# A second Relu pass on ScalarE, router logits from packed rounded halves, and an earlier root, in a graph attention and expert kernel

## The chip, the cores and the metric

The kernel runs on one core of one Trainium2 chip. The metric is device time in microseconds. The five engines of the core run their own instruction streams and meet through semaphores: TensorE (PE, with its weight loads listed as PEld), VectorE (DVE), ScalarE (ACT), GpSimd (POOL) and SyncE (SP), which issues most transfers. All rows are from one profiled execution; times in rows are microseconds from the start of its span, unless marked ns.

## The reference

For 32 graphs of 512 nodes with 256 features, in fp32:

```python
xn = layernorm(x)
v = relu(xn @ Wv + bv); q = relu(xn @ Wq + bq); k = relu(xn @ Wk + bk)
scores = q @ k.T                                   # 512 x 512 in each graph
att = softmax(scores * adj - 9e15 * (1 - adj))
x = x + relu((att @ v) @ Wo + bo)
t = layernorm(x)                                   # 16384 tokens
logits = t @ router_w.T                            # 8 experts
p = softmax(logits); the two largest, divided by their sum
x = x + t + sum over the two: weight * (gelu(t @ w1[e] + b1[e]) @ w2[e] + b2[e])
```

## The kernel before

The work has two stages, one block of engine programs each. The first takes the graphs one after the other, does the attention and the routing, and scatters each normalized token's row (with its id and its eight weights) into the DRAM region of each of its two experts. The second walks 71 blocks of 512 rows through the experts. The change is in the first stage.

Precision is kept by halves: a value is cast to a rounded form (`hi`, type F32R) and the rest is subtracted out (`lo`, made by `lo_of`), and a product is three matmuls, hi by hi, hi by lo, lo by hi (`split3`). The router logits alone are plain fp32 products.

The order of the work on every engine is written out by hand, in a function `graph(g, ...)` on each. There is no planner, and an instruction waits in its engine's order. The graph loop is software pipelined: in the program of graph g stand the attention of g, the projections q and k of g + 1, and the routing of g - 1 and g - 2. `u` counts the four tiles of q and k (two each, 128 of 256 features by 512 nodes), each in its own PSUM bank, 4 + u.

- TensorE (lines 942 to 1006): scores, v, transposes of `prob` and of the next graph's `xn`, the sum over v (L978 to L985), the q, k products u = 0 to 2, the transposes of the routing rows of g - 1 (`route_in`, L900, into banks 2 and 3), u = 3, the logits (`route_logitsT`, L907, into bank 2), the output projection `project(g, 0)`, the transposes of the logits (`route_logits`, L913), `project(g, 1)`.
- ScalarE (lines 469 to 508): Exp of the scores, copies of transposed tiles, then `apply2`, which normalizes the routing rows of g - 1 (L430), and then the four Relus of q and k (L454, from the bank into `qk_f`, which is the memory of `prob`) around the two router copies (L513), then the copy of the logits (L517).
- VectorE (lines 704 to 772): masks and maxima of the scores, residual, remainders, the layernorm statistics (`stats2` of g - 1 ends in the variance, L578), then for each u a cast of `qk_f` into `qk_hi` (L594) and a remainder into `qk_lo` (L564), and then `projected` (L785) and `route_choose`.
- GpSimd (lines 380 to 395): eight indirect scatters of the rows of g - 2 (two for each of four tiles of 128 tokens, L370), the root `root("2", g - 1)` (a power, L347, and the product norm_bias, L349, for which `apply2` waits) between the sixth and the seventh, ids, the add of `x1` (`base`, L362), the root of the attention's layernorm, and the mask's negative (L340).

In the trace's rows a view of `room` goes by the name w_hi: the halves of q, k and of the transposed `prob` appear under it, and `prob` stands for `qk_f`.

Of the kernel before, what the change touches and what calls it, by code (L numbers as in the profile page):

```python
# [18 lines left out]
P = 128  # L19
F32 = mybir.dt.float32  # L20
F32R = mybir.dt.float32r
# [12 lines left out]
def build_program(nc, x, adj, wv, bv, wk, bk, wq, bq, wo, bo, router_w, w1, b1, w2, b2, out):  # L34
# [24 lines left out]
    with ExitStack() as whole:  # L59
        def sb(stack, name, shape, dt):  # L60
            return stack.enter_context(nc.sbuf_tensor(name, shape, dt))

        def sem(name):
            return whole.enter_context(nc.semaphore(name))
# [27 lines left out]
        def early(g, n=2):  # L92

            return isinstance(g, int) and g < n
# [7 lines left out]
        with ExitStack() as ph:  # L102
# [3 lines left out]
            bias_qk = sb(ph, "bias_qk", [P, 2, C], F32)  # L106
            bo_rows = sb(ph, "bo_rows", [P, D], F32)
            router_rows = sb(ph, "router_rows", [E, D], F32)
            router_t = sb(ph, "router_t", [P, C, E], F32)
            minus_half = sb(ph, "minus_half", [P, T], F32)  # L110
            id_f = sb(ph, "id_f", [P, T], F32)

# [12 lines left out]
            v_hi = sb(ph, "v_hi", [P, T, D], F32R)  # L125
            v_lo = sb(ph, "v_lo", [P, T, D], F32R)
            prob = sb(ph, "prob", [P, T, N], F32)
            qk_f = prob
            oT_hi = sb(ph, "oT_hi", [P, C, N], F32R)
            oT_lo = sb(ph, "oT_lo", [P, C, N], F32R)  # L130
            y_sb = sb(ph, "y_sb", [P, T, D], F32)
            x1 = sb(ph, "x1", [P, T, D], F32)
            rows = sb(ph, "rows", [P, 2, T, ROW], F32)
            xn2T = sb(ph, "xn2T", [P, C, N], F32)

            neg_max = sb(ph, "neg_max", [P, T], F32)
            row_sum = sb(ph, "row_sum", [P, T], F32)
# [5 lines left out]
            rstd = {n: sb(ph, f"rstd{n}", [P, T], F32) for n in "12"}  # L143
            norm_bias = {n: sb(ph, f"norm_bias{n}", [P, T], F32) for n in "12"}

            logitsT = sb(ph, "logitsT", [E, N], F32)
            logits = sb(ph, "logits", [P, T, E], F32)
            top8 = sb(ph, "top8", [P, T, 8], F32)
            top8_at = sb(ph, "top8_at", [P, T, 8], U32)
# [30 lines left out]
            xnT_hi_ready = sem("xnT_hi_ready")  # L180
            xnT_lo_ready = sem("xnT_lo_ready")
            qk_psum = sem("qk_psum")
            qk_ready = sem("qk_ready")
            qk_hi_ready = sem("qk_hi_ready")
            qk_lo_ready = sem("qk_lo_ready")
            v_psum = sem("v_psum")
# [18 lines left out]
            base_ready = sem("base_ready")  # L205
            base_stored = sem("base_stored")
            xn2T_psum = sem("xn2T_psum")
            xn2T_ready = sem("xn2T_ready")
            logitsT_psum = sem("logitsT_psum")
            logitsT_ready = sem("logitsT_ready")  # L210
            logits_psum = sem("logits_psum")
# [22 lines left out]
            lo_made = sem("lo_made")  # L234
            bias_zeroed = sem("bias_zeroed")
            router_psum = sem("router_psum")
            router_made = sem("router_made")
            pool_step = sem("pool_step")
            rows_zeroed = sem("rows_zeroed")
# [4 lines left out]
            with nc.Block() as block:  # L244
# [56 lines left out]
                def _(pool):  # L301
# [40 lines left out]
                    def root(n, g, read):  # L342

                        wait_apart(pool, var_ready[n], g + 1)
                        if not (isinstance(g, int) and g == 0):
                            pool.wait_ge(read, g)
                        pool.tensor_tensor(rstd[n][:], var_eps[n][:], minus_half[:], ALU.pow).then_inc(root_step[n], 1)  # L347
                        pool.wait_ge(root_step[n], g + 1)
                        pool.tensor_tensor(norm_bias[n][:], neg_mean[n][:], rstd[n][:], ALU.mult).then_inc(rstd_ready[n], 1)  # L349
# [14 lines left out]
                    def scatter(g, q, some=range(T)):  # L364
                        wait_apart(pool, id_ready, g + 1)
                        wait_apart(pool, gates_ready, g + 1)
                        wait_apart(pool, slots_ready, g + 1)
                        for t in some:
                            for k in range(2):
                                pool.indirect_dma_start(  # L370
                                    rows_dram, bass.IndirectOffsetOnAxis(ap=slot[:, q, k, t:t + 1], axis=0),
                                    rows[:, q, t, :], None).then_inc(scattered[q], 16)

                    root("1", 0, xn_ready)
                    neg_of_mask(0)
                    more_constants()
# [3 lines left out]
                    def graph(g, q, pair, first=False, last=False, load_after=True):  # L380

                        if not early(g):
                            scatter(g - 2, 1 - q, range(T - 1))
                        if not first:
                            root("2", g - 1, xn2_ready)
                        if not early(g):
                            scatter(g - 2, 1 - q, range(T - 1, T))
                        if not first:
                            write_ids(g - 1, q, pair)
                            base(g - 1, q)  # L390
                        if load_after:
                            root("1", g + 2, xn_ready)
                        if not last:
                            wait_apart(pool, shift_ready, 4 * g + 4)
                            neg_of_mask(g + 1)
# [17 lines left out]
                def _(act):  # L413
# [35 lines left out]

                    def qk(g, u):  # L450
                        act.wait_ge(qk_psum, 4 * g + u + 1)
                        if not early(g, 1):
                            act.wait_ge(probT_psum, 4 * g)
                        act.activation(qk_f[:, u, :], bank[4 + u][:], ACT.Relu,  # L454
                                       bias=bias_qk[:, u // C, u % C:u % C + 1]).then_inc(qk_ready, 1)

                    apply1(0, True)
                    weights_hi("qkv")
# [51 lines left out]
                    def route_in(g):  # L510
                        for c in range(C):
                            act.wait_ge(xn2T_psum, 2 * g + c + 1)
                            act.copy(xn2T[:, c, :], bank[2 + c][:]).then_inc(xn2T_ready, 1)  # L513

                    def route_logits(g):
                        act.wait_ge(logitsT_psum, g + 1)
                        act.copy(logitsT[:], bank[2][0:E, :]).then_inc(logitsT_ready, 1)  # L517

                    def route_exp(g):
                        act.wait_ge(expo_in, g + 1)  # L520
# [28 lines left out]
                def _(dve):  # L549
# [10 lines left out]
                    def lo_of(dst, src, hi, relu):  # L560

                        if relu:
                            return dve.scalar_tensor_tensor(dst, src, 0.0, hi.bitcast(F32), ALU.max, ALU.subtract)
                        return dve.tensor_tensor(dst, src, hi.bitcast(F32), ALU.subtract)  # L564
# [25 lines left out]
                        lo_of(xnT_lo[:, c, :], bank[2 + c][:], xnT_hi[:, c, :], False).then_inc(xnT_lo_ready, 1)  # L590

                    def qk(g, u):
                        dve.wait_ge(qk_ready, 4 * g + u + 1)
                        dve.tensor_copy(qk_hi[:, u, :], qk_f[:, u, :]).then_inc(qk_hi_ready, 1)  # L594
                        dve.wait_ge(qk_hi_ready, 4 * g + u + 1)
                        lo_of(qk_lo[:, u, :], qk_f[:, u, :], qk_hi[:, u, :], False).then_inc(qk_lo_ready, 1)

                    def wide(ap):
                        return ap.to_broadcast([P, T, E])
# [92 lines left out]
                        xnT(0, c)  # L692
                    weights_lo("o", 4)
                    dve.wait_ge(router_psum, 1)
                    dve.tensor_copy(router_t[:].rearrange("p c e -> p (c e)"), bank[7][:, 0:C * E])
                    biases = bank[7][:, C * E:C * E + C * (E + 2)].rearrange("p (c e) -> p e c", c=C)
                    dve.tensor_copy(b1_all[:], biases[:, 0:E, :])
                    dve.tensor_copy(bias_qk[:], biases[:, E:E + 2, :]).then_inc(router_made, 1)
                    for u in range(2 * C):
                        qk(0, u)  # L700
# [3 lines left out]
                    def graph(g, q, first=False, last=False, load_after=True):  # L704
# [60 lines left out]
                            lo_of(oT_lo[:, c, :], bank[c][:], oT_hi[:, c, :], False).then_inc(o_lo_ready, 1)  # L765
                        if not last:
                            for u in range(2 * C):
                                qk(g + 1, u)
                        projected(g, 0)
                        if not first and not last:  # L770
                            route_choose(g - 1)
                        projected(g, 1)

                    def rest_of_v(g, i):
                        dve.wait_ge(v_hi_ready, 2 * g + i + 1)
# [3 lines left out]
                    def projected(g, i):  # L779

                        dve.wait_ge(inv_ready, g + 1)
                        dve.wait_ge(y_psum, 2 * g + i + 1)
                        for j in range(2):
                            t = 2 * i + j
                            dve.scalar_tensor_tensor(y_sb[:, t, :], bank[i][:, j * D:(j + 1) * D], row_inv[:, t:t + 1],  # L785
                                                     bo_rows[:], ALU.mult, ALU.add).then_inc(y_ready, 1)
# [22 lines left out]
                    def experts(some):  # L809

                        for n in some:
                            dve.wait_ge(experts_hi, n + 1)
                            dve.tensor_tensor(w12_lo[:, n // 2, n % 2, :], w12_lo[:, n // 2, n % 2, :].bitcast(F32),
                                              w12_hi[:, n // 2, n % 2, :].bitcast(F32), ALU.subtract)

                    finish_routing(G - 2, 0)

                    experts(range(0, 9))
                    route_choose(G - 1)
                    finish_routing(G - 1, 1)  # L820

# [49 lines left out]
                def _(pe):  # L871
# [30 lines left out]

                    def route_logitsT(g):

                        pe.wait_ge(xn2T_ready, 2 * g + 2)
                        for c in range(C):
                            i = pe.matmul(bank[2][0:E, :], router_t[:, c, :], xn2T[:, c, :], start=(c == 0), stop=(c == C - 1))  # L907
                        i.then_inc(logitsT_psum, 1)

                    def route_logits(g):  # L910
                        wait_apart(pe, logitsT_ready, g + 1)
                        for t in range(T):
                            i = pe.transpose(bank[3][:, t * E:(t + 1) * E], logitsT[:, t * P:(t + 1) * P], ident[0:E, 0:E])  # L913
                        i.then_inc(logits_psum, 1)

                    def route_ranks(g):
# [434 lines left out]
```

## Time and profile before

| | |
|---|---|
| median of the runs | 1689.1 us (3 runs, 1688.85 to 1689.5) |
| span of the profiled execution | 1688.5 us |
| TensorE busy | 1460.4 us, 86% of the span |
| VectorE busy | 1266.1 us, 75% |
| GpSimd busy | 1004.3 us, 59% |
| ScalarE busy | 864.5 us, 51% |

Busy shares are means over both stages, which have different limits. A matmul's end is modelled, so a busy TensorE is not one at its peak. In a row of the timeline, the number in brackets is the engine's idle time before the instruction and what ended it; a row with "x4" is four instructions in a row merged, and its duration runs from the first start to the last end, so neighbours that overlap show less than the sum of their single times.

### The profile page before, as it was taken

The page shows a single profiled execution, that of the slowest core. Times are in us where ns is not written, and L with a number is a line of the kernel's source. Part 1 is how long each engine was busy: PE and PEld are TensorE (multiplying, and loading weights), DVE is VectorE, ACT ScalarE, POOL GpSimd, SP SyncE. Part 2 cuts the span into 40 slices and gives each one's busy share as a digit, 9 for nine tenths or more (in the row PEclk, how much of TensorE's full clock was granted, in tenths as well). Part 3 has the DMA queues.
Part 4 walks back from the last instruction along what each step waited for, and adds up shares of the span by engine and source line. Part 5 has one row for each costly group of instructions (what it writes and reads, how often), then busy time and mean ns, then how long its engine had stood idle before and what let it go on. Part 6 is the DMA issues. An engine that isn't in the chain of part 4 may idle for free. (4 is left out here: it accounts for less than half of the span.)

```text
span 1688.5 us, 32455 instructions
## 1 busy us (share of the span) xinstructions
PE 1460.4 (86%) x8824; PEld 1208.0 (72%) x8825; DVE 1266.1 (75%) x3692; ACT 864.5 (51%) x1751; POOL 1004.3 (59%) x825
## 2 busy tenths in 40 slices
PE   6999999999999999999999982688888888888880
PEld 5877777777877777877877860677777777777770
DVE  6898898888888888988988977456666666666650
ACT  4555555455455555555554533455556555555540
POOL 3245545546456456455455455167878778787785
PEclk9999999999999999999999996799999999999995
DMA  9433333332333332333333322367778787787764
GB/s 304 154 122 117 117 131 112 113 134 107 113 139 110 107 143 108 123 123 110 135 115 106 123 73 81 100 117 128 135 128 141 133 135 129 128 140 130 134 93 52
DMA packets 138229, 208.69 MB, mean 124 GB/s; under 512 B 12356, under 2 KB 103128, under 8 KB 138072
## 3 DMA queue, kind: packets, MB, share of 16 engines
q0 software_dynamic: 54624, 78.45, 24.4%
q1 hardware_dynamic: 83392, 129.74, 24.1%
q10 hardware_dynamic: 184, 0.15, 0.1%
q8 instruction: 13, 0.21, 0.0%
q14 instruction: 16, 0.13, 0.0%
HBM read 113.10 MB, written 95.19 MB: 123 GB/s over the span
## 5 line engine op out<-in xcount | busy, mean ns | idle before, releaser
L1113 POOL DMA_INDIRECT out_rows<-y,token x284 | 464.0, 1634 | 163.2 <-DVE gate L1208 73.7
L370 POOL DMA_INDIRECT rows_dram<-rows,slot x256 | 253.8, 991 | 436.5 <-DVE slot L673 353.2
L1146 ACT ACTIVATE h_sb<-bank,b_now 128x512 f32<-128x512 f32 x142 | 97.8, 689 | 219.3 <-PE bank L1264 219.3
L1262 PE MATMUL bank<-xT_hi,now 128*128 128x512 f32 x284 | 125.6, 442 | 87.5 <-DVE xT_lo L1213 55.5
L484 ACT ACTIVATE prob<-prob,neg_max 128x512 f32<-128x512 f32 x128 | 92.2, 721 | 154.7 <-DVE neg_max L717 154.6
L1262 PE MATMUL bank<-w_hi,h_hi 128*128 x568 | 163.7, 288 | 1.8 <-issue 1.8
L1263 PE MATMUL bank<-w_lo,h_hi 128*128 x568 | 157.7, 278 | 0.0
L1264 PE MATMUL bank<-w_hi,h_lo 128*128 x568 | 157.6, 277 | 0.0
L564 DVE TENSOR_TENSOR w_hi<-prob,w_hi 128x512 fp32r<-128x512 f32 x128 | 150.9, 1179 | 4.4
L1153 ACT ACTIVATE y<-y,gate 128x256 f32<-128x256 f32 x284 | 121.7, 508 | 42.7 <-DVE y L1198 42.3
L594 DVE CAST w_hi<-prob 128x512 fp32r<-128x512 f32 x128 | 58.8, 459 | 103.4 <-ACT prob L454 103.3
L1198 DVE TENSOR_TENSOR y<-bank,b_all 128x512 f32<-128x512 f32 x142 | 91.4, 686 | 59.9 <-issue 46.4
L1262 PEld LDWEIGHTS bank<-xT_hi,now 128*128 128x128 f32 x284 | 58.1, 205 | 108.1 <-issue 94.9
L1264 PE MATMUL bank<-xT_hi,now 128*128 128x512 f32 x284 | 120.6, 424 | 0.0
L1263 PE MATMUL bank<-xT_lo,now 128*128 128x512 f32 x284 | 120.5, 424 | 0.0
L1207 DVE COPY token<-xrow 128x4 uint32<-128x4 uint32 x71 | 12.1, 171 | 141.3 <-DMA out_rows<-y,token 141.3
L347 POOL TENSOR_TENSOR rstd<-var_eps,minus_half 128x4 f32<-128x4 f32 x64 | 79.7, 1246 | 50.5 <-DVE var_eps L578 49.8
L430 ACT ACTIVATE rows<-x,norm_bias,rstd 128x256 f32<-128x256 f32 x128 | 66.4, 589 | 82.9 <-POOL norm_bias L349 82.9
L1262 PEld LDWEIGHTS bank<-w_hi,h_hi 128*128 128x128 f32 x568 | 107.0, 188 | 2.0 <-issue 2.0
L1263 PEld LDWEIGHTS bank<-w_lo,h_hi 128*128 128x128 f32 x568 | 107.1, 189 | 0.0
L1264 PEld LDWEIGHTS bank<-w_hi,h_lo 128*128 128x128 f32 x568 | 106.7, 188 | 0.0
L876 PE MATMUL bank<-w_hi 128*128 128x512 f32 x256 | 103.2, 403 | 3.9 <-DVE w_hi L564 3.9
(182 smaller groups left out, 4555.8 us busy)
## 6 DMA issues: line engine op xcount, KB each, us to landing
xrow<-rows_dram SPq DMA_DIRECT2D x71, 544.0 KB, 4.2
adj_t<-in_adj SPq DMA_DIRECT2D x32, 1024.0 KB, 5.2
x_norm<-in_x SPq DMA_DIRECT2D x32, 512.0 KB, 3.4
x_res<-in_x SPq DMA_DIRECT2D x32, 512.0 KB, 3.8
out_rows<-x SPq DMA_DIRECT2D x32, 512.0 KB, 2.8
rows_dram<-rows POOLq DMA_DIRECT2D x9, 544.0 KB, 11.4
out_rows<-y,token POOLq DMA_INDIRECT x284
w_lo<-in_L_ffn_w SPq DMA_DIRECT2D x16, 256.0 KB, 5.5
```

The source lines that it names most:

```text
L347: pool.tensor_tensor(rstd[n][:], var_eps[n][:], minus_half[:], ALU.pow).then_inc(root_step[n], 1)
L370: pool.indirect_dma_start(rows_dram, bass.IndirectOffsetOnAxis(ap=slot[:, q, k, t:t + 1], axis=0), rows[:, q, t, :], None).then_inc(scatte ...
L484: act.activation(prob[:, t, :], prob[:, t, :], ACT.Exp, bias=neg_max[:, t:t + 1], scale=-1.0, accum_out=row_sum[:, t:t + 1]).then_inc(prob ...
L564: return dve.tensor_tensor(dst, src, hi.bitcast(F32), ALU.subtract)
L876: pe.matmul(dst, a_hi, b_hi, start=start, stop=False)
L1113: pool.indirect_dma_start(out, bass.IndirectOffsetOnAxis(ap=token[:, s, t:t + 1], axis=0), y[:, s, t, :], None, compute_op=ALU.add).then_i ...
L1146: act.activation(h_sb[:, q, c, :], bank[2 + c][:], ACT.Gelu, bias=b1_now[:, q, c:c + 1]).then_inc(h_ready, 1)
L1153: k = act.activation(y[:, s, t, :], y[:, s, t, :], ACT.Copy, scale=gate[:, s, t:t + 1])
L1198: dve.tensor_tensor(y[:, s, 2 * i:2 * i + 2, :], bank[4 + 2 * (s % 2) + i][:].rearrange("p (t d) -> p t d", t=2), b2_all[:, bass.ds(e, 1), ...
L1262: pe.matmul(dst, a_hi, b_hi, start=start, stop=False)
L1263: pe.matmul(dst, a_hi, b_lo, start=False, stop=False)
L1264: return pe.matmul(dst, a_lo, b_hi, start=False, stop=stop)
```

## The change

The cast of q and k leaves VectorE. ScalarE does the Relu of each bank twice, once into the rounded half `qk_hi` and once back into the bank; VectorE takes the remainder from the bank. `qk_f` is gone. The logits become products of halves: the router's rounded half and its remainder stand beside each other as 16 columns, and two rounded halves of the rows, `xn2T_hi` from ScalarE and `xn2T_lo` from VectorE, go through them, four rounded products instead of two fp32 ones. The 16 rows of sums are added up where the logits are turned, by a matmul with a 16 x 8 matrix `fold` of ones and zeros instead of a transpose. VectorE makes the new remainder `route_in` between u = 2 and u = 3. And GpSimd puts four scatters ahead of the root instead of six.

```diff
-            router_t = sb(ph, "router_t", [P, C, E], F32)
+            router_t = sb(ph, "router_t", [P, C, 2 * E], F32R)
+            fold = sb(ph, "fold", [2 * E, E], F32)
...
-            qk_f = prob
...
-            xn2T = sb(ph, "xn2T", [P, C, N], F32)
+            xn2T_hi = sb(ph, "xn2T_hi", [P, C, N], F32R)
+            xn2T_lo = sb(ph, "xn2T_lo", [P, C, N], F32R)
...
+                    EARLY_TILES = T // 2
...
                         if not early(g):
-                            scatter(g - 2, 1 - q, range(T - 1))
+                            scatter(g - 2, 1 - q, range(EARLY_TILES))
                         if not first:
                             root("2", g - 1, xn2_ready)
                         if not early(g):
-                            scatter(g - 2, 1 - q, range(T - 1, T))
+                            scatter(g - 2, 1 - q, range(EARLY_TILES, T))
...
                     def qk(g, u):
                         act.wait_ge(qk_psum, 4 * g + u + 1)
-                        if not early(g, 1):
-                            act.wait_ge(probT_psum, 4 * g)
-                        act.activation(qk_f[:, u, :], bank[4 + u][:], ACT.Relu,
-                                       bias=bias_qk[:, u // C, u % C:u % C + 1]).then_inc(qk_ready, 1)
+                        bias = bias_qk[:, u // C, u % C:u % C + 1]
+                        act.activation(qk_hi[:, u, :], bank[4 + u][:], ACT.Relu, bias=bias).then_inc(qk_hi_ready, 1)
+                        act.activation(bank[4 + u][:], bank[4 + u][:], ACT.Relu, bias=bias).then_inc(qk_relu, 1)
...
-                            act.copy(xn2T[:, c, :], bank[2 + c][:]).then_inc(xn2T_ready, 1)
+                            act.copy(xn2T_hi[:, c, :], bank[2 + c][:]).then_inc(xn2T_hi_ready, 1)
...
-                        act.copy(logitsT[:], bank[2][0:E, :]).then_inc(logitsT_ready, 1)
+                        act.copy(logitsT[:], bank[2][0:2 * E, :]).then_inc(logitsT_ready, 1)
...
                     def qk(g, u):
-                        dve.wait_ge(qk_ready, 4 * g + u + 1)
-                        dve.tensor_copy(qk_hi[:, u, :], qk_f[:, u, :]).then_inc(qk_hi_ready, 1)
-                        dve.wait_ge(qk_hi_ready, 4 * g + u + 1)
-                        lo_of(qk_lo[:, u, :], qk_f[:, u, :], qk_hi[:, u, :], False).then_inc(qk_lo_ready, 1)
+                        dve.wait_ge(qk_relu, 4 * g + u + 1)
+                        lo_of(qk_lo[:, u, :], bank[4 + u][:], qk_hi[:, u, :], False).then_inc(qk_lo_ready, 1)
+
+                    def route_in(g, c):
+                        dve.wait_ge(xn2T_hi_ready, 2 * g + c + 1)
+                        lo_of(xn2T_lo[:, c, :], bank[2 + c][:], xn2T_hi[:, c, :], False).then_inc(xn2T_lo_ready, 1)
...
-                    dve.tensor_copy(router_t[:].rearrange("p c e -> p (c e)"), bank[7][:, 0:C * E])
+                    router_f = bank[7][:, 0:C * E].rearrange("p (c e) -> p c e", c=C)
+                    dve.tensor_copy(router_t[:, :, 0:E], router_f).then_inc(router_hi_made, 1)
+                    dve.tensor_tensor(fold[:], ident[0:2 * E, 0:E], ident[0:2 * E, E:2 * E], ALU.add)
...
+                    dve.wait_ge(router_hi_made, 1)
+                    lo_of(router_t[:, :, E:2 * E], router_f, router_t[:, :, 0:E], False)
...
                             for u in range(2 * C):
+                                if u == 2 * C - 1 and not first:
+                                    for c in range(C):
+                                        route_in(g - 1, c)
                                 qk(g + 1, u)
                         projected(g, 0)
...
                         projected(g, 1)
+                        if last:
+                            for c in range(C):
+                                route_in(g - 1, c)
...
-                    experts(range(0, 9))
+                    experts(range(0, 6))
+                    for c in range(C):
+                        route_in(G - 1, c)
+                    experts(range(6, 9))
                     route_choose(G - 1)
...
                     def route_logitsT(g):
 
-                        pe.wait_ge(xn2T_ready, 2 * g + 2)
+                        pe.wait_ge(xn2T_hi_ready, 2 * g + 2)
+                        pe.wait_ge(xn2T_lo_ready, 2 * g + 1)
                         for c in range(C):
-                            i = pe.matmul(bank[2][0:E, :], router_t[:, c, :], xn2T[:, c, :], start=(c == 0), stop=(c == C - 1))
+                            pe.matmul(bank[2][0:2 * E, :], router_t[:, c, :], xn2T_hi[:, c, :], start=(c == 0), stop=False)
+                        for c in range(C):
+                            pe.wait_ge(xn2T_lo_ready, 2 * g + c + 1)
+                            i = pe.matmul(bank[2][0:2 * E, :], router_t[:, c, :], xn2T_lo[:, c, :], start=False, stop=(c == C - 1))
                         i.then_inc(logitsT_psum, 1)
...
-                            i = pe.transpose(bank[3][:, t * E:(t + 1) * E], logitsT[:, t * P:(t + 1) * P], ident[0:E, 0:E])
+                            i = pe.matmul(bank[3][:, t * E:(t + 1) * E], logitsT[:, t * P:(t + 1) * P], fold[:], start=True, stop=True)
```

## Rows read from the trace of the kernel before

**Rows 1.** The page: its first line.
```profile
span 1688.5 us, 32455 instructions
```

**Rows 2.** Stretches: busy us (x instructions) by engine, PEclk, DMA share, GB/s.
```profile
193.80:941.00 747.20, 718.97 (x4265) 573.99 (x4264) 647.33 (x2080) 397.31 (x816) 399.93 (x383) 1.00 0.34 120
...
916.00:919.00 3.00, 1.25 (x10) 1.21 (x11) 0.67 (x2) 3.00 (x7) 2.27 (x3) 1.00 0.13 46
```

**Rows 3.** Waits, 130 to 960: us in total, times, longest us.
```profile
PE bank L900 <- ACT rows L430: 30.6, 27, 2.9
...
PEld bank L970 <- ACT prob L484: 6.4, 26, 0.6
```

**Rows 4.** GpSimd in order of time: start us, us, engine line op.
```profile
504.05 0.96 POOL L370 DMA_INDIRECT rows_dram<-rows,slot  x1 [0.30 <-issue]
...
507.56 1.04 POOL L347 TENSOR_TENSOR rstd<-var_eps,minus_half 128x4 f32<-128x4 f32 x1
508.68 0.20 POOL L349 TENSOR_TENSOR norm_bias<-neg_mean,rstd 128x4 f32<-128x4 f32 x1
...
512.91 2.52 POOL L362 TENSOR_TENSOR x<-x,rows 128x1024 f32<-128x1024 f32 x1
...
517.53 2.37 POOL L340 TENSOR_SCALAR neg_mask<-adj_t 128x2048 f32<-128x2048 f32 x1
```

**Rows 5.** ScalarE in order of time, the same graph.
```profile
509.00 2.08 ACT L430 ACTIVATE rows<-x,norm_bias,rstd 128x256 f32<-128x256 f32 x4 [2.51 <-POOL norm_bias L349]
510.98 1.24 ACT L454 ACTIVATE prob<-bank,bias_qk 128x512 f32<-128x512 f32 x2
512.12 1.06 ACT L513 COPY xn2T<-bank 128x512 f32<-128x512 f32 x2
513.07 1.28 ACT L454 ACTIVATE prob<-bank,bias_qk 128x512 f32<-128x512 f32 x2
...
530.82 0.59 ACT L448 CAST xnT_hi<-bank 128x512 fp32r<-128x512 f32 x1 [0.56 <-PE bank L884]
```

**Rows 6.** VectorE in order of time, the same graph.
```profile
504.98 0.17 DVE L578 TENSOR_SCALAR var_eps<-mv 128x4 f32<-128x4 f32 x1
...
512.19 0.69 DVE L564 TENSOR_TENSOR w_hi<-prob,w_hi 128x512 fp32r<-128x512 f32 x1
512.80 0.42 DVE L594 CAST w_hi<-prob 128x512 fp32r<-128x512 f32 x1
513.25 2.73 DVE L564 TENSOR_TENSOR w_hi<-prob,w_hi 128x512 fp32r<-128x512 f32 x1
...
518.03 0.87 DVE L785 SCALAR_TENSOR_TENSOR y_sb<-bank,row_inv,bo_rows 128x256 f32<-128x256 f32 x2
...
530.38 1.28 DVE L564 TENSOR_TENSOR w_hi<-bank,w_hi 128x512 fp32r<-128x512 f32 x2
```

**Rows 7.** TensorE and its weight loads in order of time, the same graph.
```profile
509.44 0.39 PE L877 MATMUL bank<-xnT_lo,wk_hi 128*128 128x512 f32 x1
509.68 0.40 PE L878 MATMUL bank<-xnT_hi,wk_lo 128*128 128x512 f32 x1
511.13 1.09 PE L900 MATMUL bank<-ident,rows 128*128 128x128 f32 x8 [1.05 <-ACT rows L430]
...
513.55 1.88 PE L907 MATMUL bank<-xn2T,router_t 128*8 128x512 f32 x4
...
515.37 0.39 PE L876 MATMUL bank<-wo_hi,oT_hi 128*128 128x256 f32 x1
...
517.00 0.32 PEld L913 LDWEIGHTS bank<-ident,logitsT 8*128 8x128 f32 x4
...
L913 PEld LDWEIGHTS bank<-ident,logitsT x96: 132/137/138, 205.6 to 923.8; 8*128 8x128 f32 x96
```

**Rows 8.** VectorE's last of the first stage, ScalarE's first of the second.
```profile
1051.41 4.42 DVE L813 TENSOR_TENSOR w_lo<-w_lo,w_hi 128x512 fp32r<-128x512 f32 x7
...
1060.50 1.27 ACT L1138 CAST now<-w_hi 128x512 fp32r x2 [22.34 <-PEq L244]
```

More of the change, by code:

```diff
@@ L144, in build_program @@
             norm_bias = {n: sb(ph, f"norm_bias{n}", [P, T], F32) for n in "12"}
-            logitsT = sb(ph, "logitsT", [E, N], F32)
+            logitsT = sb(ph, "logitsT", [2 * E, N], F32)
             logits = sb(ph, "logits", [P, T, E], F32)
@@ L182, in build_program @@
             qk_psum = sem("qk_psum")
-            qk_ready = sem("qk_ready")
+            qk_relu = sem("qk_relu")
             qk_hi_ready = sem("qk_hi_ready")
@@ L207, in build_program @@
             xn2T_psum = sem("xn2T_psum")
-            xn2T_ready = sem("xn2T_ready")
+            xn2T_hi_ready = sem("xn2T_hi_ready")
+            xn2T_lo_ready = sem("xn2T_lo_ready")
             logitsT_psum = sem("logitsT_psum")
@@ L236, in build_program @@
             router_psum = sem("router_psum")
+            router_hi_made = sem("router_hi_made")
             router_made = sem("router_made")
```

## The prediction

> **What bounds the kernel now.** I read the page first: it spans 1688.5 us in one execution [rows 1], and the median of the runs shown is 1689.1, so 0.6 us lie around the span. The sum below is made against 1688.5 and the 0.6 is added back. Then the view by stretches: 24 graphs of the attention stage take 747.2 us, 31.13 us each, with TensorE (PE) busy 719 us of it at a granted clock of 1.00, VectorE (DVE) 647 us, ScalarE (ACT) 397 us and GpSimd (POOL) 400 us [rows 2]. So this stage is near TensorE's limit, and ScalarE has room. The change touches only this stage, the constants ahead of it and the few microseconds between it and the experts.
>
> Next the waits: TensorE loses time at two places. At the transposes of the normalized rows (L900) it waits 30.6 us over 27 graphs for ScalarE, and at the transposes of prob (L970) its weight loads wait 6.4 us over 26, a quarter of a microsecond each [rows 3]. Then I laid one graph out in order of time on each engine. On GpSimd the fourth scatter ends at 505.01, the sixth releases the root at 507.56, and norm_bias follows at 508.68 [rows 4]. ScalarE has sat idle 2.51 us when it starts normalizing at 509.00 [rows 5]; TensorE has done three of four q, k projections by 509.91 (509.68 plus the 0.23 that its neighbours are apart) and starts the transposes only at 511.13 [rows 7]. The second thing to see is VectorE's remainder at 513.25: 2.73 us, where a 0.69 us form of its kind is usual, while GpSimd's add of x1 runs from 512.91 to 515.43 [rows 4, 6].
>
> **The change, part by part.** Times are those of the graph shown.
>
> *Root after four scatters.* The two scatters that move are only reordered: GpSimd issues all eight either way, and the add of x1 stays within a few tenths of 512.91. The fourth scatter ends at 505.01. VectorE's variance is done at 504.98 + 0.17 = 505.15 [rows 6]; I allow 0.19 for the wait, so the root starts at 505.34. Norm_bias starts 1.12 later and ends 0.20 after that, and ScalarE's normalization starts 0.12 behind it (508.88 to 509.00) [rows 4, 5]: 506.78 instead of 509.00, 2.22 us earlier. ScalarE is free by 506.49. TensorE's wait at L900 is gone: the rows are normalized by 508.86, before its third projection ends at 509.91. What is late next is the router path behind it.
>
> *Relu twice.* The four normalizations take 1.98 (509.00 to 510.98). Two Relus take 1.14 (510.98 to 512.12), 0.57 each, and the two router copies 0.95 (512.12 to 513.07), 0.475 each [rows 5]. The order on ScalarE becomes: two Relus for u=0, two for u=1, the two copies, two for u=2, two for u=3. From 506.78: normalized at 508.76, the copies start at 508.76 + 4 x 0.57 = 511.04 (TensorE's transposes, 1.09 at most from 509.91 [rows 7], are done by 511.00), u=2 starts at 511.99, its second Relu at 512.56, done after 0.69 at 513.25. No row shows a Relu from a PSUM bank into the same bank. Its bounds: the copy's 0.475, and 0.57 plus another 0.475 if reading and writing one bank exclude each other; I take 0.57, the form that differs in the destination alone.
>
> *VectorE.* Four casts go, 0.45 each with their gap (512.80 to 513.25). The remainder now reads a bank and one SBUF tile. Does GpSimd's add still hold it up? The nearest row: at 518.03 a VectorE pair of that kind (bank and bo_rows) takes its usual 0.87 inside GpSimd's 2.37 us neg_mask, started at 517.53 [rows 4, 6]. So I take no stall. The remainder of u=2 starts at 513.26, the next 0.59 later (two take 1.28, one 0.69) [rows 6]: the new remainder of router bank 0 starts at 513.85 and is done at 514.54, that of bank 1 at 515.13, that of u=3 at 515.7. So VectorE is free over 2 us before the 518.03 of today. But TensorE's logits now wait for the remainder of bank 0, and everything behind them in its order (output projection, fold, scores) waits too.
>
> *Router logits.* Today two full-precision products are four instructions of 0.435, 513.55 to 515.37 with 0.08 to the projection [rows 7]. After: four rounded products at 0.23 or 0.24 (509.44 to 509.68), 0.93. They start at 514.54 + 0.09 = 514.63 and the projection at 514.63 + 0.93 + 0.08 = 515.64, 0.27 later than the 515.37 of today. TensorE, which ended its fourth projection at about 512.3 (513.55 less the 1.22 by which the transposes start sooner), has stood still 2.3 us: the saved 0.9 of products and the saved wait are spent there. Against this stands 0.13: with TensorE late, VectorE's chain of remainders ahead of the variance is set by the cast of xnT, done at 530.82 + 0.59 = 531.41 [rows 5], where VectorE now comes to it at 530.38 + 2 x 0.59 = 531.56 [rows 6]; the root comes that much earlier. Net + 0.14.
>
> *Fold.* Four transposes become four full-precision products of the packed logits. Going by L907, where each such product is two instructions, that is eight pairs. Four weight loads of 128 columns take 0.32, one 0.14, so 0.06 apart [rows 7]: + 4 x 0.06 = 0.24. Bounds: 0 (hidden behind the next load), and 4 x 0.12 = 0.48 at the spacing of the output projection's products (twelve of them between 515.37 and 517.00, after a start of about 0.2).
>
> *Sum.* Scores start 0.14 + 0.24 = 0.38 later. The wait of a quarter microsecond at L970 [rows 3] takes up 0.25 of it, as VectorE, which today goes without a gap from its last remainder into y_sb at 518.03, is early by more. Left: + 0.13 a graph. 29 graphs have scatters, a root and a next graph: + 3.8 us. The first routed graph has no scatters to move, so it pays part of the 2.49 by which ScalarE's start to projection grows (8.86 for 6.37): between 0 and 2.5, I take 1. In the last routing two more VectorE remainders and the fold stand ahead of its last remainders, which end at 1055.83; the experts start at 1060.50 [rows 8]. Between 0 (hidden by the last scatters) and 2.4, I take 1.5. Constants: a few short VectorE instructions, under half a microsecond, against a few casts saved in graph 0: 0. Total + 6.3: 1694.8 of span, 1695.4 of time.
>
> Two rules of the Trainium skill bear on the doubled Relu, and they pull apart. By the rows, a Relu costs ScalarE 0.57, the cast it replaces cost VectorE 0.45, so three added Relus on the path cost 1.71 where three casts stood at 1.35. "ScalarE: Activation LUTs", section "Rules for kernel authors", says to use VectorE rather than ScalarE for a Relu; by it the move would lose, as an estimate, 29 x 0.36 = 10 us if both engines stood equally on the path, which is no term of mine.
>
> **The rivals.**
>
> *Relu as cheap as a copy, and the kernel is faster.* Six Relus stand on the path to the router remainder. At the copy's 0.475 they save 6 x 0.095 = 0.57, the projection starts 0.43 earlier than today, and a graph changes by 0.13 - 0.57 = - 0.44: 29 x - 0.44 + 2.5 = - 10, 1679. For it: the copy reads the same kind of bank. Against it: the bias is an added operand, and half of the six are the old form with a measured 0.57. It decides from a saving of 0.22 a graph (6.3 / 29), 0.036 a Relu, or if VectorE's freed 2 us reach further than I think. The same page, in "Step-by-step: what each stage is for", says that ScalarE reaches PSUM faster than SBUF; by that the three second Relus at least would lean this way. No row here shows it.
>
> *Even.* With a fold at 0 the graph changes by - 0.11, 29 x - 0.11 + 2.5 = - 0.7: 1688.
>
> *One bank at a time.* If the Relu in place takes 0.475 more, three of them cost 1.43 a graph, + 41: about 1737. Nothing in the trace speaks for it or shows its like.
>
> *GpSimd's add still stops the remainder.* Then the remainder of u=2 waits from 513.26 to 515.43, 2.2 a graph, + 63: about 1758. The pair at 518.03 speaks against.
>
> *The clock falls in the longer pause.* One pause in the trace leaves TensorE 1.25 us busy of 3 and the granted clock stays at 1.00, the 2.4 GHz level [rows 2]; I give it no case of its own.
>
> *The change doesn't do what it says:* the root could stay late only if the variance did; it is ready 2.4 us before today's root.
>
> **How the numbers follow.** Forecast, somewhat slower, 0.41; even within 0.2% (3.4 us, about what a measurement of this kernel can tell from no change), 0.25; faster, 0.27; the two long stalls together, 0.07. So faster 0.27, same 0.25, slower 0.48. The forecast's own range is 1692.5 to 1712 (fold at 0.48 gives + 7, chain terms 0.1 off each as much). The range of 8 in 10 reaches to the fast rival: 1676 to 1714.
>
> **What would show it.** Right: normalization of the rows at about 6.7 us after the graph's first TensorE product of the output sum instead of 9.0; no wait at L900; a new wait of about 2.3 us at the logits for VectorE; remainders of 0.69 only; the projection's start within 0.3 of today's. Wrong: a Relu into PSUM far from 0.69; a remainder stretched beside GpSimd's add; the logits not waiting; a period under 31.0.

## The result and the profile after: 1745.4 us, 3.3% slower

The changed kernel takes 1745.36 us (median of 4 runs, 1742.59 to 1749.72) beside 1689.3 (1688.85 to 1691.88): ratio 1.0329, 95% interval 1.0315 to 1.0343. The forecast was 1695, range 1676 to 1714. The sign was right; the size, and the range with it, were wrong by 31 us at its edge.

The page of the changed kernel, its first line and the row of granted clocks (40 slices, tenths of full speed), answers to [rows 1].

```profile
span 1745.6 us, 32685 instructions
...
PEclk9998989999898999899898897599999998999995
```

The isolated 8s in the first half are what to see: something takes the clock down in some slices of the attention stage and not in others. So the stage is cut at the start of GpSimd's add of x1 (L365), one stretch for each graph. Columns are as in [rows 2]: length, busy time by engine, granted clock, DMA share, GB/s. Two of the 30 stretches:

```profile
108.99:140.47 31.48, 29.05 (x182) 24.76 (x182) 24.97 (x85) 18.96 (x39) 14.96 (x18) 1.00 0.35 120
140.47:176.52 36.05, 33.65 (x182) 28.83 (x182) 25.05 (x85) 18.92 (x39) 14.94 (x18) 0.86 0.30 104
```

A graph is 31.48 us long at a clock of 1.00, and 36.05 at a mean of 0.86, with the same count of TensorE instructions. Of the 30 stretches, 12 show a clock under 1.00: eight about 4.6 us longer than 31.48 (one of these another 1.5, which the same graph also loses at full clock once the pause is filled, below), two by 3.0, two by 1.5: 46 us without that 1.5. That alone is four fifths of the loss. Before, a graph took 31.13 at 1.00 [rows 2], so the other part is 0.35 a graph, some 10 us.

Now one graph in which the clock fell, engine by engine, as [rows 4 to 7] show one of before. GpSimd and ScalarE (start us, us, engine, line, operation, and in brackets the idle time before it and what ended it):

```profile
529.06 1.04 POOL L350 TENSOR_TENSOR rstd<-var_eps,minus_half 128x4 f32<-128x4 f32 x1 [0.33 <-DVE var_eps L582]
...
536.54 2.35 POOL L365 TENSOR_TENSOR x<-x,rows 128x1024 f32<-128x1024 f32 x1
...
530.50 2.08 ACT L435 ACTIVATE rows<-x,norm_bias,rstd 128x256 f32<-128x256 f32 x4 [0.26 <-POOL norm_bias L352]
532.49 0.67 ACT L458 ACTIVATE w_hi<-bank,bias_qk 128x512 fp32r<-128x512 f32 x1
533.06 0.63 ACT L459 ACTIVATE bank<-bank,bias_qk 128x512 f32<-128x512 f32 x1
...
534.76 1.08 ACT L517 CAST xn2T_hi<-bank 128x512 fp32r<-128x512 f32 x2
```

VectorE and TensorE of the same graph:

```profile
537.01 0.69 DVE L568 TENSOR_TENSOR w_hi<-bank,w_hi 128x512 fp32r<-128x512 f32 x1 [1.44 <-ACT bank L459]
537.62 1.28 DVE L568 TENSOR_TENSOR xn2T_lo<-bank,xn2T_hi 128x512 fp32r<-128x512 f32 x2
...
535.59 0.39 PE L897 MATMUL bank<-xnT_hi,wk_lo 128*128 128x512 f32 x1
538.36 0.64 PE L927 MATMUL bank<-xn2T_hi,router_t 128*16 128x512 f32 x2 [2.38 <-DVE xn2T_lo L568]
...
539.29 0.36 PE L895 MATMUL bank<-wo_hi,oT_hi 128*128 128x256 f32 x1
539.44 0.42 PE L896 MATMUL bank<-wo_lo,oT_hi 128*128 128x256 f32 x1
539.66 0.42 PE L897 MATMUL bank<-wo_hi,oT_lo 128*128 128x256 f32 x1
```

Much of the forecast is there: root after four scatters, two Relus, remainders at 0.69 while GpSimd's add runs, a pause of 2.38 us at the logits. But then, from the second product of the output projection on, an instruction starts every 0.22 us (539.44, 539.66) where 0.12 is usual. Stretches of 0.7 to 2 us around that point:

```profile
537.00:538.00 1.00, 0.00 (x0) 0.00 (x0) 0.99 (x2) 1.00 (x2) 1.00 (x1) 1.00 0.00 0
538.36:539.30 0.94, 0.94 (x5) 0.49 (x6) 0.94 (x2) 0.00 (x0) 0.94 (x2) 1.00 0.00 0
539.30:540.00 0.70, 0.70 (x5) 0.70 (x4) 0.20 (x1) 0.51 (x1) 0.62 (x2) 0.53 0.00 0
540.00:542.00 2.00, 2.00 (x11) 1.78 (x9) 0.00 (x0) 1.78 (x5) 1.82 (x2) 0.50 0.76 262
...
549.00:550.00 1.00, 1.00 (x5) 0.79 (x4) 0.75 (x3) 0.00 (x0) 0.00 (x0) 0.71 0.00 0
550.00:551.00 1.00, 1.00 (x17) 0.68 (x15) 0.26 (x3) 0.00 (x0) 0.00 (x0) 1.00 0.00 0
```

TensorE stands still, works on for nearly a microsecond at 1.00 (the 2.4 GHz level), and then, busy all the time, goes at 0.50 (1.2 GHz) for about ten microseconds. The 0.53 and 0.71 are stretches that hold a change of level. The waits from 130 to 980 us (total, times, longest), which answer to [rows 3], name the pause; no wait for the normalized rows is left but one of 0.4:

```profile
PE bank L927 <- DVE xn2T_lo L568: 63.5, 26, 3.2
PE bank L919 <- ACT rows L435: 0.4, 1, 0.4
```

In each of the 26 graphs it is about 2.4 us (in one 3.2). It lowers the clock in some and leaves it alone in others.

### The profile page after: what moved, and what is told of

Same layout as the page of the kernel before. It is cut to its first block and busy times, and to the rows that moved or that the text cites. A ratio compares the mean times of both kernels' runs of the same rounds, so it can differ in the third digit from the quotient of the medians.

```text
span 1745.6 us, 32685 instructions
## 1 busy us (share of the span) xinstructions
PE 1475.6 (85%) x8952; PEld 1274.1 (73%) x8953; DVE 1200.7 (69%) x3630; ACT 939.1 (54%) x1879; POOL 954.4 (55%) x825
## 5 line engine op out<-in xcount | busy, mean ns | idle before, releaser
L568 DVE TENSOR_TENSOR w_hi<-bank,w_hi 128x512 fp32r<-128x512 f32 x256 | 172.9, 687 | 115.3 <-ACT bank L459 115.3
L722 DVE SCALAR_TENSOR_TENSOR prob<-bank,adj_t 128x512 f32<-128x512 f32 x128 | 88.5, 692 | 44.0 <-PE bank L897 43.3
L895 PE MATMUL bank<-w_hi 128*128 128x512 f32 x256 | 109.7, 429 | 2.1 <-DVE w_hi L568 2.1
L896 PE MATMUL bank<-w_hi 128*128 128x512 f32 x256 | 105.3, 411 | 0.0
L897 PE MATMUL bank<-w_hi 128*128 128x512 f32 x256 | 104.5, 408 | 0.0
```

What stands on the lines that cost most here:

```text
L895: pe.matmul(dst, a_hi, b_hi, start=start, stop=False)
L896: pe.matmul(dst, a_hi, b_lo, start=False, stop=False)
L897: return pe.matmul(dst, a_lo, b_hi, start=False, stop=stop)
```

## The experiments

Three explanations were held against each other: the pause lets the clock fall and the fall is most of the loss (A); the light new instructions, the fold or the products with 16 columns out, let it fall (B); or the clock has little to do with the loss, and the longer chain of waits brings it (C).

| kernel | median us | ratio to before [95%] | a graph, us |
|---|---|---|---|
| changed | 1745.4 | 1.0329 [1.0315, 1.0343] | 31.48 or up to 36.06 |
| pause filled | 1701.0 | 1.0052 [1.0035, 1.0069] | 31.48 |
| router remainders first | 1648.7 | 0.9742 [0.9726, 0.9759] | 29.77 |
| projection first | 1665.0 | 0.9835 [0.9818, 0.9851] | 30.27 |
| before, paused | 1819.0 | 1.0748 [1.0730, 1.0766] | 34.3 or 35.8 |
| remainders first, no fold | 1647.4 | 0.9754 [0.9737, 0.9770] | 29.77 |
| before, early root alone | 1671.8 | 0.9892 [0.9875, 0.9908] | 30.2 to 31.4 |
| remainders first, late root | 1701.5 | 1.0067 [1.0050, 1.0084] | 31.55 |
| both orders | 1648.6 | 0.9756 [0.9739, 0.9772] | 29.77 |
| both, y_sb first | 1637.3 | 0.9693 [0.9677, 0.9709] | 29.17 and 29.57 |
| the same, no fold | 1637.0 | 0.9687 [0.9671, 0.9703] | 29.18 and 29.56 |

The first four experiments ran beside a median of 1692.2 for the kernel before, the next four beside 1689.4 and the last two beside 1689.3; the ratios take that out.

**The pause filled.** The changed kernel, with ten products behind TensorE's last q, k projection. Their result is not used; the wait is the one that the projection has anyway.

```
+ pe.wait_ge(o_hi_ready, 2 * g + 2)
+ pe.wait_ge(o_lo_ready, 2 * g + 2)
+ for i in range(10):
+     pe.matmul(bank[1][:], w_hi["q"][:, 0, 0:P], xnT_hi[:, 0, :], start=True, stop=True)
  route_logitsT(g - 1)
```

> The changed kernel, with ten matmuls of no use (512 columns, into bank 1, overwritten later) put into the 2.4 us in which TensorE waits ahead of the router logits. Nothing else moves. Theory A (the pause lets the granted clock fall, in about one graph of three, 4.6 us each): the clock stays at 1.00 in every graph, each takes about 31.5 us, time 1697 to 1704. Theory B (the light new instructions let it fall, the eight small pairs of the fold or the products with 16 columns out): graphs at 0.86 remain, 1735 to 1750. Theory C (the clock has little to do with it, the longer chain costs the time): 1740 or more.

One of its stretches and, of the timeline, the filler and the logits behind it:

```profile
139.71:171.20 31.49, 31.34 (x194) 26.65 (x193) 24.93 (x85) 18.94 (x39) 15.00 (x18) 1.00 0.34 119
...
516.80 2.43 PE L1028 MATMUL bank<-xnT_hi,wq_hi 128*128 128x512 f32 x10
519.34 0.63 PE L927 MATMUL bank<-xn2T_hi,router_t 128*16 128x512 f32 x2
```

Work that nobody needs makes the kernel 2.7% faster: 0.0277 x 1689.3 is 47 us, the 46 counted in the 12 graphs. The period is still 31.48, so nothing but the clock was mended. A holds: the light instructions are all still there and the clock stays at 1.00, which rules out B, and C can have at most the 0.5% by which this kernel is slower than before.

**The wait itself taken away.** The changed kernel, with VectorE making the router remainders one q, k remainder sooner.

```
- if u == 2 * C - 1 and not first:
+ if u == 2 * C - 2 and not first:
```

> The changed kernel, with VectorE's two router remainders put ahead of the remainder of u=2 instead of u=3. They wait for ScalarE's copies alone, which stand ahead of the Relus of u=2. Theory A: the pause shrinks from 2.4 to about 0.3 us, the clock stays at 1.00, the projection starts 2.1 us earlier in the graph and the period goes to about 29.5 us: 1635 to 1660, faster than the kernel before. Theory B: the same chain, but the clock still falls in a third of the graphs: 1675 to 1700. Theory C: 1635 to 1660 as well, with graphs at 1.00 having been 31.5 us only by chance.

Its stretches are 29.77 us, all at 1.00, and its timeline shows the remainder in time and the logits with hardly a wait:

```profile
521.78 1.28 DVE L568 TENSOR_TENSOR xn2T_lo<-bank,xn2T_hi 128x512 fp32r<-128x512 f32 x2
522.51 0.64 PE L927 MATMUL bank<-xn2T_hi,router_t 128*16 128x512 f32 x2 [0.23 <-DVE xn2T_lo L568]
...
526.84 1.82 DVE L623 TENSOR_TENSOR shifted<-logits,top 128x32 f32<-128x32 f32 x1
```

It beats both kernels, by an edit of one digit. Beside the filled kernel, which is at 1.00 throughout as well, it is 52 us faster (1.0052 to 0.9742): that is about what the pause costs as a wait, apart from the clock. Against the kernel before this cost did not show, as the rest of the change had saved most of it. (The 1.82 at L623 comes back below.)

**Another order on TensorE.** The changed kernel, with half of the projection ahead of the logits and half behind.

```
+ project(g, 0)
  route_logitsT(g - 1)
- project(g, 0)
+ project(g, 1)
  route_logits(g - 1)
- project(g, 1)
```

> The changed kernel, with TensorE's order turned: project 0, router logits, project 1, fold, instead of logits, project 0, fold, project 1. VectorE keeps its order. Theory A: 1.5 us of the pause is filled by the projection, a pause of about 0.9 is left, clock 1.00, period about 30.4 us: 1655 to 1680. Theory B: the fold now stands alone ahead of the scores, the clock falls as often as now: 1700 to 1730.

The wait at the logits is 0.97 a graph, all graphs are at 1.00, 1665 us. Useful work in the pause does what the filler did, and shortens the graph too.

**The pause alone, in the kernel before.** No fold, no packed halves, no second Relu; TensorE waits for VectorE's last q, k remainder but one ahead of the logits.

```
+ pe.wait_ge(qk_lo_ready, 4 * g + 7)
  route_logitsT(g - 1)
```

> The kernel before with one wait added: TensorE's fp32 router logits wait for VectorE's remainder of u=2, about 2.5 us later than today. No fold, no packed halves, no second Relu. Projection 2.5 us later in each graph, of which 0.25 is taken up: 29 times 2.2 is 64 us. Theory A: the granted clock falls in some graphs as in the changed kernel, time 1780 to 1810, graphs at 0.86 beside graphs at 1.00. Theory B: clock 1.00 in all graphs, 1745 to 1765.

Two stretches, the wait over 130 to 980 us:

```profile
221.34:257.15 35.81, 31.26 (x180) 24.08 (x179) 27.22 (x88) 16.57 (x35) 16.67 (x17) 0.95 0.29 104
257.15:291.48 34.33, 29.73 (x180) 24.00 (x179) 27.21 (x88) 16.57 (x35) 16.71 (x18) 1.00 0.30 109
...
PE bank L907 <- DVE w_hi L564: 84.2, 24, 3.6
```

The clock falls here as well, in 23 of 30 stretches (the first of 38.93 us from 74.00 included), with none of the change's instructions in it. Two sizes missed: the wait costs 3.2 us a graph directly, not the 2.2 expected, and a fall mostly only 1.5 us. A pause of 3.5 us here thus costs a shorter fall than one of 2.4 in the changed kernel, and some graphs go through it at 1.00. In about half of the falls the clock is down before TensorE is back at work. The end of one pause and the logits behind it, which start at 225.51:

```profile
224.90:225.51 0.61, 0.00 (x0) 0.00 (x0) 0.61 (x2) 0.00 (x0) 0.53 (x2) 0.79 0.78 280
225.51:228.50 2.99, 2.98 (x4) 0.38 (x4) 0.98 (x2) 0.00 (x0) 2.69 (x2) 0.50 0.33 118
```

**What the parts are worth.** Four kernels side by side. First the fold, taken out of the kernel with the router remainders first: six rounded products into eight rows, and transposes again.

```
- pe.matmul(bank[2][0:2 * E, :], router_t[:, c, :], xn2T_hi[:, c, :], ...)
+ pe.matmul(bank[2][0:E, :], router_t[:, c, 0:E], xn2T_hi[:, c, :], ...)
+ pe.matmul(bank[2][0:E, :], router_t[:, c, E:2 * E], xn2T_hi[:, c, :], ...)
...
- i = pe.matmul(bank[3][:, t * E:(t + 1) * E], logitsT[:, t * P:(t + 1) * P], fold[:], start=True, stop=True)
+ i = pe.transpose(bank[3][:, t * E:(t + 1) * E], logitsT[0:E, t * P:(t + 1) * P], ident[0:E, 0:E])
```

> The kernel that makes the router remainders ahead of u=2, with the logits kept in eight rows: six rounded products instead of four, and four plain transposes instead of the fold. Two products more cost 2 x 0.235 = 0.47 us a graph. If the fold costs what the changed kernel's trace shows (0.99 against 0.34, so 0.65), a graph takes 29.77 + 0.47 - 0.65 = 29.6 us and the kernel 1641 to 1648 us. If it costs the 0.24 of the prediction, a graph takes 30.0 and the kernel 1652 to 1658 us. In both, the first product of the four or eight behind the projection to the next projection instruction is to be read in the timeline.

The time is within the range of the first theory, but for another reason: the period stays at 29.77, while TensorE waits 7.3 us over 27 graphs for prob. TensorE is not what sets these graphs, so the fold's price can't be read from this time. It can from the rows of this trace: four transposes at 526.53, the next projection at 526.87, 0.34 us.

Then the early root alone in the kernel before (four scatters for six ahead of the root):

> The kernel before with one edit: four scatters instead of six ahead of the root. By the prediction's own step TensorE's wait at the normalized rows goes, and its transposes start 1.22 us sooner. If TensorE alone set the period, a graph would take 29.9 us and the kernel about 1654 us. If VectorE's remainder, still stretched beside GpSimd's add, now holds the scores, only 0.3 to 0.6 us of it is left: 1672 to 1681 us. If the early root were worth nothing, 1689 us.

1671.8, just below the middle case, and its reason holds in part. In eleven of 27 graphs one of VectorE's remainders still takes 2.75 beside GpSimd's add, and a period is long or short by this:

```profile
355.71:387.10 31.39, 30.37 (x180) 24.09 (x178) 29.18 (x89) 16.78 (x34) 16.63 (x18) 1.00 0.33 119
...
417.68:447.85 30.17, 29.64 (x178) 24.07 (x178) 26.63 (x87) 16.66 (x34) 16.17 (x17) 1.00 0.35 124
...
356.05 2.75 DVE L564 TENSOR_TENSOR w_hi<-prob,w_hi 128x512 fp32r<-128x512 f32 x1
...
391.51 1.88 DVE L621 CAST top_at<-top_at 128x8 f32<-128x8 uint32 x1
...
PE bank L900 <- ACT rows L430: 0.4, 1, 0.4
```

Ten of the eleven stretches with such a remainder are 31.0 to 31.4 us long (the other, around 450, 32.5); of those from 139 to 878 in which all remainders are 0.69, all but one are 30.2 to 30.6 (that one 29.4). The wait for the rows, 1.1 a graph before [rows 3], is gone; what TensorE still waits for is the router's choice and prob, 0.4 us a graph each. (The 1.88 at L621 comes back below.) So the early root by itself is worth 18 us, and the other two parts, as they were ordered, cost 74. What the doubled Relu and the packed logits are worth each by itself was not run.

Third, the kernel with the remainders first and the root late again (`EARLY_TILES = T - 1`):

> The kernel that makes the router remainders ahead of u=2, with six scatters ahead of the root as before the change. If the early root carries the gain of that kernel, the wait of TensorE for the normalized rows comes back (1.1 to 1.3 us a graph) and with it the logits move: periods of 30.9 to 31.2 us, 1682 to 1692 us. If the gain came from the Relu and the remainders alone, the time stays at 1649 us. If the wait for the rows and that for the router remainder run together into over 2 us of pause, lower clocks in some graphs as well: above 1700 us.

```profile
PE bank L919 <- ACT rows L435: 32.7, 27, 3.0
PE bank L927 <- DVE xn2T_lo L568: 28.8, 27, 1.1
```

Both waits are back, 1.2 and 1.07 us a graph (130 to 980 us), 2.3 together, with a period of 31.55. I had expected 30.9 to 31.2 or, with falls, over 1700; it is over 1700 almost without them. All graphs but one are at 1.00: two separate pauses of a microsecond do not do what one of 2.4 does. And the one graph that fell did not have two such pauses, but a single long one:

```profile
927.80 0.87 PE L919 MATMUL bank<-ident,rows 128*128 128x128 f32 x6 [2.97 <-ACT rows L435]
...
929.18:961.25 32.07, 30.66 (x183) 25.25 (x182) 25.04 (x86) 18.69 (x39) 15.00 (x18) 0.95 0.33 117
```

Last, both orders together:

> Both orders together: router remainders ahead of u=2 on VectorE, and half of the output projection ahead of the logits on TensorE. The wait at the logits was 0.23 us in the one and 0.97 in the other, so here it is gone. If TensorE sets the period, a graph takes 29.3 to 29.55 us and the kernel 1635 to 1643 us; if VectorE's or ScalarE's chain of remainders has become the limit, it stays at 1649 us.

TensorE's wait at the logits is gone, and the period is 29.77 to the hundredth, as in the two kernels beside it. So another engine must close the loop. VectorE's timeline shows a place:

```profile
526.11 0.86 DVE L801 SCALAR_TENSOR_TENSOR y_sb<-bank,row_inv,bo_rows 128x256 f32<-128x256 f32 x2
528.12 0.19 DVE L618 COPY logits<-bank 128x32 f32<-128x32 f32 x1 [1.15 <-PE bank L936]
```

VectorE waits for the logits between two pairs of y_sb whose second pair could already run.

**A faster version.** Both orders, and on VectorE the second pair of y_sb ahead of the router's choice.

```
  projected(g, 0)
+ projected(g, 1)
  route_choose(g - 1)
- projected(g, 1)
```

> The kernel with both orders (router remainders ahead of u=2, half of the output projection ahead of the logits), with both pairs of y_sb ahead of the router's choice on VectorE. That kernel takes 29.77 us a graph though TensorE no longer waits at the logits; VectorE stands idle 1.15 us for the logits between the pairs of y_sb. If VectorE's chain is the limit, the second pair (0.87) moves into that wait: a graph takes 28.9 us if nothing else ends last, or 29.25 if TensorE does, since its waits for prob are 0.3 to 0.5 a graph: 1622 to 1636 us. If VectorE is not the limit, 1648 us.

> The same with the logits in eight rows: two products more (0.47) and plain transposes for the fold (0.65 less). If TensorE is the limit by now, a graph is 0.18 shorter than in the kernel beside it, some 5 us. If VectorE still is, no difference over 2 us.

1637.3 and 1637.0. Of the 0.87 a graph between 0.2 and 0.6 comes back (29.17 and 29.57 in turn), a little less than expected. The edit touches VectorE's order alone, so this order was the limit at 29.77. Without the fold nothing is gained that can be told apart, so TensorE's fold is not the limit now either; what sets 29.17 and 29.57 is not shown. Against the changed kernel, 0.9693 / 1.0329 is 6.2% less.

## Why the prediction was wrong

**The step that failed is the rival "The clock falls in the longer pause".** The prediction found the pause, placed it and sized it at 2.3 us (2.4 measured), and then gave the clock "no case of its own", because one pause of before, 2.9 us long [rows 3], had left it at 1.00 [rows 2]. One pause was no evidence on a pause that would come back in every graph: in the changed kernel 18 of 30 graphs also keep 1.00, and any one of them would have led to the same words. At the same place, with a pause of 2.97, the kernel with the late root did fall. By the lengths that the trace after shows, the rival would have been a large one: a stretch of ten microseconds at 0.50 costs five, and 29 graphs make up to 145 us. It got neither a price nor a chance, and so the range ended at 1714. "TensorE: Matmul & The Clock Gate" of the Trainium skill, section "HAM oscillation — how this bites in real kernels", tells of a kernel in which a wait of about 3 to 5 us drops the clock at every stage of its loop. This trace agrees that such a fall comes back with the wait, 12 times for 46 us, but here 2.4 us were enough, and 18 of 30 graphs went through them at 1.00.

**At full clock the sum was nearly right, in part by errors that cancel.** With the pause filled the kernel is slower by 0.35 to 0.69%, 5.9 to 11.7 us, where the sum said 6.3. The loop can be followed along TensorE's order. One graph of before:

```profile
500.04 0.47 PE L876 MATMUL bank<-w_hi,v_hi 128*128 128x512 f32 x1
...
517.00 0.41 PE L913 MATMUL bank<-ident,logitsT 8*128 8x8 f32 x4
517.34 0.39 PE L876 MATMUL bank<-wo_hi,oT_hi 128*128 128x256 f32 x1
...
518.87 0.40 PE L876 MATMUL bank<-w_hi 128*128 128x512 f32 x1
...
528.38 1.97 PE L970 MATMUL bank<-ident,prob 128*128 128x128 f32 x16
...
531.21 0.47 PE L876 MATMUL bank<-w_hi,v_hi 128*128 128x512 f32 x1
```

The same points of the changed kernel, in a graph at 1.00:

```profile
492.23 0.47 PE L895 MATMUL bank<-w_hi,v_hi 128*128 128x512 f32 x1
...
507.81 0.28 PE L895 MATMUL bank<-wo_hi,oT_hi 128*128 128x256 f32 x1
...
509.32 1.05 PE L936 MATMUL bank<-fold,logitsT 16*128 16x8 f32 x8
510.31 0.38 PE L895 MATMUL bank<-wo_hi,oT_hi 128*128 128x256 f32 x1
...
511.83 0.40 PE L895 MATMUL bank<-w_hi 128*128 128x512 f32 x1
...
521.11 1.91 PE L993 MATMUL bank<-ident,prob 128*128 128x128 f32 x16
...
523.77 0.48 PE L895 MATMUL bank<-w_hi,v_hi 128*128 128x512 f32 x1
```

- *Output sum to projection:* 15.58 for 15.33 (to 515.37 of [rows 7]), + 0.25. Predicted + 0.14. Right within 0.1.
- *Projection to scores:* 4.02 for 3.50, + 0.52. Predicted + 0.24, bounds 0 to 0.48. **The fold was mis-sized:** its eight instructions take 0.99 to the next one where the transposes took 0.34, + 0.65, of which shorter gaps around them give 0.13 back. The bounds came from weight loads and large products; no row of before showed a small full-precision product.
- *Scores to the transposes of prob:* 9.28 for 9.51, - 0.23. Predicted - 0.25. Right.
- *Transposes to the next output sum:* 2.66 for 2.83, - 0.17, which was not in the sum: 0.07 in the transposes of prob and 0.10 in those of xn behind them. What had held them up is not shown.

Together + 0.37, for 0.13 predicted. Over 29 graphs that is 10.7 us, already more than the 8.8 (0.52%) of the filled kernel, so the 2.5 us that the sum had for what comes once do not show; that its total of 6.3 came so near is luck.

**The other steps.** The root moved as said: normalization 6.73 after the output sum's first product (530.50 less 523.77), predicted 6.74 and 6.7; the wait at L900 is gone. A Relu into its own bank costs 0.57 from start to start, the value taken: a single one takes 0.65 (median), less than the 0.69 of one into SBUF, but the next starts no sooner. Neither "one bank at a time" nor "as cheap as a copy" came about. The remainders did not stall: all are 0.69, that of u=2 inside GpSimd's 2.35 us add, where a remainder with both inputs in SBUF took 2.73 before [rows 6]. "SBUF — State Buffer" of the Trainium skill, section "Who interferes with whom", says that a VectorE instruction with two SBUF inputs contends with a GpSimd one that reads SBUF. It says that one with a single SBUF input does not, outside VectorE's 2-port modes, which copies and casts among others can enter. Both rows agree. So does `shifted`, with two inputs in SBUF: it took 1.82 inside GpSimd's neg_mask in the kernel with the remainders first, though its usual time in the changed kernel is 0.19. One SBUF input alone is no safeguard, though: the cast `top_at` took 1.88 inside neg_mask in the kernel with the early root alone, 0.17 in the changed kernel. Whether it ran in such a mode no run shows.

The forecast also took the order of VectorE's work as given. TensorE's next instruction needs the remainder of router bank 0, and that stands behind the remainder of u=2, which nothing on TensorE needs before the scores; one place earlier it comes in time.

## What to carry to other kernels

When a change moves a wait onto TensorE, ask what it does to the granted clock before its length is written off against what was saved: here 2.4 us of idleness that the saved 2 us had paid for cost 1.5 to 4.6 us more in two graphs of five. Filling the pause gave back the clock's part; only taking it away gave back the wait's, another 52 us. One harmless pause in a trace of before shows only that a pause can be harmless; a pause in every pass of a loop needs a price and a chance. The mending is an order: the one remainder that the next TensorE instruction waits for goes ahead of those that nobody waits for yet.

## What the runs showed of the hardware

- In the changed kernel the clock did not fall in the pause but about one microsecond after TensorE was at work again (538.36, first lower stretch from 539.30), and there it came back only after ten microseconds of unbroken work at 0.50; four of the 12 falls cost less, 1.5 to 3.0 us. In the paused kernel of before about half of the falls began in the pause itself (0.79 in the stretch from 224.90, work again at 225.51).
- Equal pauses are not equal: about 2.4 us in each graph, and 12 of 30 graphs fell, at first each third one in a fixed pattern. Longer pauses in the kernel before (3.5 us) brought falls more often, in 23 of 30, but for less: mostly 1.5 us. Single pauses of 2.9 and 2.97 us at one place left it at 1.00 in one kernel and lowered it in another. Two pauses of 1.1 us in one graph left it at 1.00 in every graph that had them. What chooses the graph is open; no run was made for it.
- Four full-precision products of 16 rows by 8 columns cost 0.99 us as eight instructions, four transposes of 8 rows 0.34.
- This kernel is faster with TensorE's pause filled by work that nobody uses than with TensorE idle: 1701 against 1745 us.
- Beside GpSimd's add or mask a VectorE instruction with both inputs in SBUF took 2.73 for 0.69 or 1.82 for 0.19, and a cast with one SBUF input 1.88 for 0.17.
